# A 16-bit compare laid out in pairs, one multiplication moved between engines, shorter score steps and a shorter general path

**Trace summary.** How to read it: one execution, slowest core, us unless ns; L and a number is a source line. 1 busy time by engine, 2 the same in 40 slices (tenths; PEclk the granted TensorE clock), 3 DMA queues, 4 the chain that set the end, 5 groups by cost and what they waited for, 6 DMA issues and landing times. The chain is left out here.

```text
span 2448.8 us, 36792 instructions
## 1 busy us (share of the span) xinstructions
PE 2073.5 (85%) x12595; PEld 1676.3 (68%) x12596; DVE 1617.6 (66%) x3601; ACT 1193.3 (49%) x3129; POOL 774.5 (32%) x848
## 2 busy tenths in 40 slices
PE   5999999979999998887877778777777777767799
PEld 4999999944646447887766767676767676754445
DVE  4999999900000004998688989898989898973200
ACT  4999999900000004886455555454545454543300
POOL 3000000000000000000377777777777777750000
PEclk7999999989999998999899999999999998987799
DMA  4345455588787973753445454545454545440586
GB/s 104 108 148 152 126 162 157 154 296 278 269 301 226 337 247 74 131 113 63 126 139 165 140 164 140 165 139 166 138 166 139 166 138 165 140 131 28 178 302 202
DMA packets 450148, 409.17 MB, mean 167 GB/s; under 512 B 185866, under 2 KB 359796, under 8 KB 449946
## 3 DMA queue, kind: packets, MB, share of 16 engines
q1 hardware_dynamic: 406132, 298.75, 40.3%
q0 software_dynamic: 38656, 106.27, 14.8%
q10 hardware_dynamic: 5158, 1.61, 0.3%
HBM read 275.48 MB, written 110.58 MB: 158 GB/s over the span
## 5 line engine op out<-in xcount | busy, mean ns | idle before, releaser
L1637 POOL DMA_INDIRECT l_kv_rows<-rows_kv,src_i x784 | 746.5, 952 | 264.8 <-issue 216.4
L1838 PE MATMUL psum<-w_onehot,w_lo_weighted 128*128 128x225 f32 (+4 forms) x1960 | 368.2, 338 | 28.0 <-DVE w_onehot L1732 27.9
L1838 PEld LDWEIGHTS psum<-w_onehot,w_lo_weighted 128*128 128x128 f32 x1960 | 343.3, 205 | 53.3 <-DVE w_onehot L1732 46.5
L745 PE MATMUL psum<-w_onehot,w_lo_weighted 128*128 128x225 f32 (+4 forms) x1960 | 340.5, 320 | 4.5 <-DVE w_onehot L718 4.5
L1732 DVE TENSOR_SCALAR w_onehot<-psum,blk_key 128x225 f32<-128x225 f32 (+4 forms) x980 | 341.8, 394 | 0.0
L1087 PE MATMUL psum<-l_dense_in,l_h_rows 128*128 128x512 f32 (+2 forms) x870 | 340.8, 538 | 0.0
L745 PEld LDWEIGHTS psum<-w_onehot,w_lo_weighted 128*128 128x128 f32 x1960 | 320.2, 191 | 8.0 <-DVE w_onehot L718 4.6
L1673 ACT ACTIVATE w_lo_weighted<-w_lo,blk_w 128x128 f32<-128x128 bf16 x980 | 308.6, 395 | 0.0
L1822 PE MATMUL psum<-l_messages_exps,l_onehot 128*64 128x136 f32 x1568 | 205.1, 284 | 116.3 <-DVE l_messages_exps L1789 116.2
L1131 DVE TENSOR_TENSOR l_layer_out<-psum,dinv_bcast 128x512 f32<-128x512 f32 (+2 forms) x21 | 13.1, 624 | 419.3 <-PE psum L1087 396.6
L765 ACT ACTIVATE w_lo_weighted<-w_lo,blk_w 128x128 f32<-128x128 bf16 x882 | 275.2, 406 | 20.9 <-DVE w_lo L711 19.6
(11 more groups left out here) (286 smaller groups left out, 2774.8 us busy)
## 6 DMA issues: line engine op xcount, KB each, us to landing
l_dense_in<-dense_w SPq DMA_DIRECT2D x87, 1280.0 KB, 6.5
dense_w<-w_columns SPq DMA_DIRECT2D x25, 1600.0 KB, 8.6
dense_w<-w_columns SPq DMA_DIRECT2D x12, 3200.0 KB, 12.8
counts<-w_count_columns SPq DMA_DIRECT2D x25, 800.0 KB, 5.2
l_dense_in<-dense_w SPq DMA_DIRECT2D x18, 960.0 KB, 5.0
l_dense_in_early<-dense_w SPq DMA_DIRECT2D x13, 1280.0 KB, 7.2
l_kv_rows<-rows_kv,src_i POOLq DMA_INDIRECT x784
l_dense_in<-dense_w SPq DMA_DIRECT2D x17, 452.5 KB, 3.7
```

What stands on the lines that cost most here:

```text
L745: last = nc.tensor.matmul(A_PS[p % 2][:, j % 2, a:a + n], LW[:, k, t, :], OH[:, k, o:o + n], start=(t == 0), stop=(t == TB - 1), skip_grou ...
L1637: pool.indirect_dma_start(out=KV[:, k, t, :], out_offset=None, in_=t_kv, in_offset=bass.IndirectOffsetOnAxis(ap=srcI[:, g, t:t + 1], axis= ...
L1838: last = nc.tensor.matmul(B_PS[j % 2][:, a:a + n], BLW[:, j % SL, t, :], BOH[:, j % SL, o:o + n], start=(t == 0), stop=(t == TB - 1), skip ...
```

**Starting point.**

| | before |
|---|---|
| median of 3 runs | 2443.16 us (2437.85 to 2443.53) |
| the profiled execution's own time | 2450.54 us |
| its span | 2448.8 us |
| busy: PE / PE weight load / DVE / ACT / POOL | 85% / 68% / 66% / 49% / 32% |
| mean granted TensorE clock | 0.939 |

**Reference program.**

```python
def _L0_gnn_ref(x, edge_index, edge_weight, W0, b0, W1, b1, W2, b2):
    ...
    def _gcn_conv(x, row, col, norm, W, b):
        h = x @ W
        msg = norm[:, None] * h[row]
        out = jax.ops.segment_sum(msg, col, num_segments=x.shape[0])
        return out + b

def _L1_gnn_ref(node_states, edges, kernel, kernel_attention):
    ...
    logits = jax.nn.leaky_relu((e_feat @ kernel_attention)[:, 0], negative_slope=0.2)
    scores = jnp.exp(jnp.clip(logits, -2.0, 2.0))
    denom = jax.ops.segment_sum(scores, src, num_segments=n_nodes)
    alpha = scores / denom[src]
    out = jax.ops.segment_sum(h[dst] * alpha[:, None], src, num_segments=n_nodes)
```

**Patch.** The low bits `LO` are stored twice, side by side, and the compare in `build` runs over pairs of neighbours, so that the last dimension of both inputs has stride one. VectorE makes the fifth weighted tile in every block, ScalarE four in every block. In the score stage the last columns beyond node 3125 are no longer computed. In the general path and its siblings, several branches on the same register are merged into one for each engine, and TensorE's 25 unrolled pieces become a loop over two.

```diff
-        LO = sb("blk_src_lo", [P, TB, NBK], FP16)
+        LO = sb("blk_src_lo", [P, TB, NBK, 2], FP16)
...
-                        copy(to, ps[i % 4][:, 0:n * rows].rearrange("p (t g) -> p t g", t=n)).then_inc(done, 1)
+                        at = ps[i % 4][:, 0:n * rows].rearrange("p (t g) -> p t g", t=n)
+                        if len(to.shape) == 4:
+                            at = at[:, :, :, None].to_broadcast([P, n, rows, 2])
+                        copy(to, at).then_inc(done, 1)
...
-                            shape = [P, TB, P]
-                            V.tensor_tensor(LB[:, k, :, :], iota128[:, None, :].to_broadcast(shape),
-                                            LO[:, :, j:j + 1].to_broadcast(shape), ALU.is_equal).then_inc(s_lb, 1)
-                            if j % 2:
-
-                                dve.wait_ge(s_lb, j + 1)
-                                V.tensor_scalar(LW[:, k, TB - 1, :], LB[:, k, TB - 1, :], weights[:, TB - 1, j:j + 1], None, ALU.mult)
+                            shape = [P, TB, P // 2, 2]
+                            V.tensor_tensor(LB[:, k, :, :].rearrange("p t (l two) -> p t l two", two=2),
+                                            iota128.rearrange("p (l two) -> p l two", two=2)[:, None, :, :].to_broadcast(shape),
+                                            LO[:, :, j, None, :].to_broadcast(shape), ALU.is_equal).then_inc(s_lb, 1)
+                            dve.wait_ge(s_lb, j + 1)
+                            V.tensor_scalar(LW[:, k, TB - 1, :], LB[:, k, TB - 1, :], weights[:, TB - 1, j:j + 1], None, ALU.mult)
...
-                            for t in range(TB - j % 2):
+                            for t in range(TB - 1):
...
-                with pe.If(R > 1), pe.Fori(0, R - 1) as r:
...
-                with pe.If(R > 1):
+                with pe.If(R > 1):
+                    with pe.Fori(0, R - 1) as r:
...
+                            piece(0, n * NB + 1, n * NB + 1)
+                            with pe.Fori(0, NB // 2) as i:
+                                piece(1, n * NB + i * 2 + 2, n * NB + i * 2 + 1)
+                                piece(0, n * NB + i * 2 + 3, n * NB + i * 2 + 2)
...
+                def width(i):
+                    b, b0_, n = steps[i]
+                    return min(n * P, N - b0_ * P) if n == 13 else n * P
...
-                            q, m = i % 2, n * P
+                            q, m = i % 2, width(i)
...
+                        V.memset(SM[:, :, N - 12 * P:13 * P], 0.0).then_inc(d_zero, 1)
...
-                                            LO[:, :, j:j + 1].to_broadcast(shape), ALU.is_equal).then_inc(b_lb, 1)
+                                            LO[:, :, j, 0:1].to_broadcast(shape), ALU.is_equal).then_inc(b_lb, 1)
```

More of the change, by code:

```diff
@@ L289, in block_group @@
             def block_group(r, a, h):
-                return [r[:, h, t * P:(t + 1) * P] for t in range(TB)], HB, a[:, :, h * HB:(h + 1) * HB], TB
+                to = a[:, :, h * HB:(h + 1) * HB, :] if len(a.shape) == 4 else a[:, :, h * HB:(h + 1) * HB]
+                return [r[:, h, t * P:(t + 1) * P] for t in range(TB)], HB, to, TB
             groups = [block_group(r, a, h) for r, a in ((c_w, WC), (c_lo, LO), (c_hi, HI), (c_dl, DL), (c_w3, W3C)) for h in range(2)]
@@ L898, in sp_part @@
                                 sp.dma_start(o, i).then_inc(g_wld, 16)
[L899 to L913, removed]
+                    with sp.Fori(0, R - 1) as r:
+                        with sp.Fori(0, NG) as g:
+                            n = r * NG + g
+                            sp.wait_ge(opened, r + 1)
+                            sp.sem_inc(g_go, 1)
+                            b = sp.value_load(basei[0:1, bass.ds(g, 1)], min_val=0, max_val=LAST)
+                            sp.wait_ge(g_free, n + 1)
+                            sp.sem_inc(g_go, 1)
+                            sp.dma_start(ST[:, :, :], dense[:, :, bass.ds(b, W)]).then_inc(g_ld, 16)
+                            sp.wait_ge(f_add, n * NB + NB + 1)
+                            sp.sem_inc(g_go, 1)
+                            sp.dma_start(dense[:, :, bass.ds(b, W)], ST[:, :, :]).then_inc(g_st, 16)
+                            sp.wait_ge(g_st, n * 16 + 16)
+                            sp.sem_inc(g_free, 1)
                     if degrees:
@@ L943, in dve_part @@
                     dve.wait_ge(g_set, 4)
[L944 to L978, removed]
@@ L979, in dve_part, with add @@
-                with dve.If(R > 1):
+                    with dve.Fori(0, R - 1) as r:
+                        round_setup(dve, [upd, opened], r)
+                        with dve.Fori(0, NG) as g:
+                            n = r * NG + g
+                            tiles = lambda a: a.rearrange("p g t -> p (g t)")
+                            at = bass.ds(g, 1)
+                            shape = [P, TILES, W]
+                            V.tensor_tensor(OHD[:], iota64[:, None, :].to_broadcast(shape),
+                                            tiles(relc[:, at, :])[:, :, None].to_broadcast(shape), ALU.is_equal).then_inc(f_eq, 1)
+                            dve.wait_ge(f_eq, n + 1)
+                            V.tensor_tensor(OHW[:], OHD[:], tiles(GW[:, at, :])[:, :, None].to_broadcast(shape), ALU.mult).then_inc(f_oh, 1)
+                            V.tensor_tensor(LOH[:], iota400[:, None, 0:P].to_broadcast([P, TILES, P]),
+                                            tiles(GP[:, 0, at, :])[:, :, None].to_broadcast([P, TILES, P]), ALU.is_equal).then_inc(f_oh, 1)
+                            dve.wait_ge(f_oh, n * 2 + 2)
+                            if degrees:
+                                b = dve.value_load(basei[0:1, at], min_val=0, max_val=LAST)
+                                dve.wait_ge(f_dmm, n + 1)
+                                dve.wait_ge(f_dev, n + 1)
+                                V.tensor_tensor(DINV[:, bass.ds(b, W)], DINV[:, bass.ds(b, W)], ps[0][:, 0:W], ALU.add).then_inc(f_dev, 1)
+                            def add(h):
+                                dve.wait_ge(f_mm, n * NB + h + 1)
+                                if h == 0:
+                                    dve.wait_ge(g_ld, n * 16 + 16)
+                                V.tensor_tensor(ST[:, h, :], ST[:, h, :], ps[1 + h % 2][:, 0:W], ALU.add).then_inc(f_add, 1)
+                            for h in range(NB):
+                                V.tensor_scalar(M8[:, h % 2, :], tiles(GP[:, 1, at, :]), float(h), None, ALU.is_equal).then_inc(f_m8, 1)
+                                dve.wait_ge(f_m8, n * NB + h + 1)
+                                if h >= 2:
+                                    dve.wait_ge(f_mm, n * NB + h - 1)
+                                V.tensor_tensor(OHH[:, h % 2, :, :], OHW[:], M8[:, h % 2, :, None].to_broadcast(shape), ALU.mult).then_inc(f_hh, 1)
+                                if h:
+                                    add(h - 1)
+                            add(NB - 1)
@@ L1007, in pe_part, with piece @@
-                with pe.If(R > 1):
+                with pe.If(R > 1):
+                    with pe.Fori(0, R - 1) as r:
+                        with pe.Fori(0, NG) as g:
+                            n = r * NG + g
+                            pe.wait_ge(f_oh, n * 2 + 2)
+                            if degrees:
+                                pe.wait_ge(f_dev, n + 1)
+                                for t in range(TILES):
+                                    last = nc.tensor.matmul(ps[0][:, 0:W], ones[:], OHW[:, t, :], start=(t == 0), stop=(t == TILES - 1))
+                                last.then_inc(f_dmm, 1)
+                            def piece(q, made, added):
+                                pe.wait_ge(f_hh, made)
+                                pe.wait_ge(f_add, added)
+                                for t in range(TILES):
+                                    last = nc.tensor.matmul(ps[1 + q][:, 0:W], LOH[:, t, :], OHH[:, q, t, :],
+                                                            start=(t == 0), stop=(t == TILES - 1))
+                                last.then_inc(f_mm, 1)
+                            if degrees:
+                                pe.wait_ge(f_dev, n + 2)
+                            piece(0, n * NB + 1, n * NB + 1)
+                            with pe.Fori(0, NB // 2) as i:
+                                piece(1, n * NB + i * 2 + 2, n * NB + i * 2 + 1)
+                                piece(0, n * NB + i * 2 + 3, n * NB + i * 2 + 2)
@@ new lines, in s_act, with stage, body @@
+                    with act.Fori(0, R - 1) as r:
+                        with act.Fori(0, G_PAIRS) as i:
+                            n = r * G_PAIRS + i
+                            act.wait_ge(opened, r + 1)
+                            def stage(s):
+                                act.wait_ge(s_gp[s], n + 1)
+                                g = bass.ds(4 * i + 2 * s, 2)
```

(169 more changed lines are left out.)

285 lines of the change are left out of this document (48 added, 237 removed).

**After the run.**

| | before | after |
|---|---|---|
| median of 3 runs | 2443.16 us | 2418.34 us (2411.38 to 2419.54) |
| span of the profiled execution | 2448.8 us | 2416.6 us |
| busy: PE / PE weight load / DVE / ACT / POOL | 85 / 68 / 66 / 49 / 32% | 85 / 69 / 66 / 48 / 32% |

The account below looks back on a forecast made before the run. The prediction took VectorE to bound the building, with TensorE next in line and capping the gain. Building 11, score steps 4 and borders 4 us summed to 19 us, so 2424 us, between 2408 and 2434.

Parts of the forecast that it names:

- The compare would go at two elements a step, 0.33 us less: Building of the first weighted matrix: VectorE's compare with paired 16-bit inputs saves some 0.33 us a block, 0.66 us a pair.
- The second multiplication in a pair costs VectorE 0.32 us: Building of the weighted matrix: the fifth multiplication in every block costs VectorE 0.32 us more for a pair.
- ScalarE's loss of one multiplication in nine takes 0.31 us off it: Building of the weighted matrix: ScalarE does one of nine multiplications in a pair less, about 0.31 us.
- TensorE sets the pace once VectorE is relieved: Building of the weighted matrix: VectorE gains about 0.34 us a pair, then TensorE, with unchanged work, sets the pace.
- TensorE had 2.4% idle, so the building gains at most 10 to 11 us: Building of the weighted matrix: TensorE's 2.4% idle over some 410 us caps the gain at 10 to 11 us.
- The pace of a pair: Building of the weighted matrix: a pair of blocks was taken to need near 4.17 us before the change.
- The score steps save 3.8 us: Score stage: 24 steps shrink from 1664 to 1589 elements in two VectorE operations, 3.8 us less.
- A single jump and shorter code give 1 us at each of four borders: Borders between stages, where the skipped general path is branched over: an estimated 1 us less at each of four, 4 us.
- The strongest way to a slower kernel, the compare staying at 0.82 us, 2466 us: Building: pair layout leaves the compare unchanged, VectorE carries 31 us more, less 8 us elsewhere: 2466 us; slower given 0.05.

**Why the prediction held, and where its terms were off.**

The main cause of the measured gain is VectorE's paired compare in the building of the weighted matrix. Before, VectorE was the engine without slack: 98.85 us busy of 100. The compare fell from 820 to 491 ns for 196 blocks, VectorE fell behind TensorE as the limit, and the building shrank from 416.5 to 398.2 us. With the compare alone put back to one element a step, that stage took 447.1 us and the kernel 2463.25 us, against 2418.34 us changed and 2443.16 us before; its price of 31 us for the second multiplication is in that. With the building's changes alone put into the kernel before, the stage took 398.2 us and the kernel 2426.76 us, 13.6 us less than the kernel before beside it (8 to 18 us by the interval). The rest of the gain is 6.3 and 3.7 us at two borders and 3.6 us in the scores, less 1.9 and 3.4 us in two stretches that became longer.

- **The compare would go at two elements a step, 0.33 us less.** Right: 0.329 us less. What the Trainium skill says in "VectorE: DVE Perf Modes", section "What auto-detection actually checks", is that two results a cycle come if every tensor is 16-bit with step 1 or -1; the three tensors here are, in the changed form, and the trace agrees. Before, one input had step 0 in its last dimension, at 820 ns.
- **The second multiplication in a pair costs VectorE 0.32 us.** Right: with the old compare and this multiplication the building took 30.6 us more than before, 0.31 us a pair.
- **ScalarE's loss of one multiplication in nine takes 0.31 us off it.** Right in size (2.77 us for nine, 2.45 for eight) and of no use: with the paired compare but ScalarE at nine multiplications a pair, the kernel took 2418.83 us. The prediction did not count a gain for it.
- **TensorE sets the pace once VectorE is relieved.** Right: with one of its 15 products of a block left out, the building took 385.7 us instead of 398.2 and the kernel 2410.75 us.
- **TensorE had 2.4% idle, so the building gains at most 10 to 11 us.** Wrong in size, and the largest miss of the sum: it gained 18.3 us (2.42% of 410 us is 9.9 us, and the sum took 11). The failed step is that TensorE's matmul busy time of 97.58 us was taken as work that leaves 2.4% of room. The rows of one form, between 100 and 450 us, before and then after:

```profile
L745 PE MATMUL psum<-w_onehot,w_lo_weighted 128*128 128x225 f32 x656 | 151.9, 353 | 0.0
L752 PEld LDWEIGHTS psum<-w_onehot,w_lo 128*128 128x128 bf16 x820 | 72.3, 103 | 16.7 <-ACT w_count_columns L780 11.9
```

```profile
L748 PE MATMUL psum<-w_onehot,w_lo_weighted 128*128 128x225 f32 x689 | 159.6, 353 | 0.0
L755 PEld LDWEIGHTS psum<-w_onehot,w_lo 128*128 128x128 bf16 x864 | 81.3, 106 | 2.0
```

  One such product has a record of 353 ns in both kernels, while a product of any form starts every 139 ns before (2526 in 350 us) and every 132 ns after (2653). So the records overlap (their ends are modelled), and a short wait of TensorE hides under the record that is still running. The weight loads show it: they idle 16.7 us for the count products before, 11.9 of it behind ScalarE's eviction, and 2.0 us after. Between 300 and 400 us they were busy 94.59 us before. Of the building's 416.5 us that leaves 22.5 us at most, and 18.3 came: afterwards they were busy 98.91 us. The row that the prediction quoted held this better number beside the one it used. The Trainium skill says in "Perfetto Trace Analysis", section "Identifying the Most-Contended Engine", that matmul busy time is no good measure of how close TensorE is to its limit, and that LDWEIGHTS busy is one to use instead; this trace agrees, with 97.58 against 94.59 us. The pace of a pair was too low as well, 4.17 us in place of the measured 4.27.
- **The score steps save 3.8 us.** Right: 3.6 us (183.8 to 180.2). The two kernels with the old steps took 183.8 and 184.0 us there, the six with the shorter ones 180.1 to 180.7.
- **A single jump and shorter code give 1 us at each of four borders.** Wrong in size and place: 6.3 us at the first, 3.7 us at the last, and no gain at the others. Both gains belong to TensorE: with its part of the general path alone as before, the first products started 8.1 us after the loads instead of 1.7, the last border took 5.7 us instead of 2.2, and the kernel took 2423.16 us (an interval that overlaps the changed kernel's, so the starts decide and not the time). And both come from the length of the code jumped over: with the single branch kept but the 25 pieces unrolled again, the products started 7.9 us after the loads, and the last border took 5.4 us. Against them stand the 1.9 us at the end of the third layer and the 3.4 us behind the first, so the net is 4.7 us: close to the 4 us of the sum, and by luck.
- **The strongest way to a slower kernel, the compare staying at 0.82 us, 2466 us.** It did not come about, but the run that restores the old compare measured 2463.25 us: the price was right.

The sum of 2424 us was 5.7 us above the measured 2418.34. In the traces the building came out 7.3 us better than forecast, and the rest near its forecast only because gains and losses at the borders cancelled. So the order of limits was right, VectorE first and TensorE next, while the total owes part of its closeness to luck. The stages add up to 26.6 us and the medians show about 25; setup and third layer, which the change leaves alone, differed by 3 to 4 us each between the profiled executions, so the last 2 us can't be placed.

The 3.4 us behind the first layer go with TensorE's granted clock. In the eight kernels traced, that stretch took 33.5 us at a mean granted clock of 0.90 (two kernels), 35.1 to 35.2 us at 0.85 (three) and 36.8 to 36.9 us at 0.81 (three). Each of the three groups holds kernels with the looped and with the unrolled general path, so the loop does not decide it. There is one trace of each kernel, so it is open whether anything in the change set it, or chance.

**What to carry to other kernels.**

Ask TensorE's room of its weight-load time in a window, not of its matmul busy time: here a stage with 97.6% matmul busy time still became 4.4% shorter. When three engines are within a few per cent of each other, relieving the one without idle time pays only until the next; the engine that a wait names (here ScalarE's eviction) need not be the one that is late. A compare against a broadcast value in 16 bits can be brought from one to two elements a step by storing the value twice, at the price of a copy twice as wide in the setup; and code that is never run, but jumped over, deserves a loop, though the loop had a price of 1.9 us elsewhere here.

**What the runs showed of the hardware.**

- A compare of 640 16-bit elements on VectorE took 820 ns with one input repeated by a step of 0 in the last dimension, and 491 ns with both inputs in neighbouring pairs.
- The same products on TensorE, between the first layer's last product and the first score step, kept it busy 27.89 us at a mean granted clock of 0.90 and 31.25 us at 0.81. Such a mean is a mix of its two levels, 2.4 GHz (1.00) and 1.2 GHz (0.50).
- Jumping over TensorE's unrolled general path (25 pieces of 8 products in each copy) cost 6 us at a border where the looped form did not; the number of branches made no difference (8.1 us with two, 7.9 us with one, 1.7 us with one and the loop). The Trainium skill, "Runtime: NRT & Kernel Launch", section "Instruction fetch mechanics", says that a taken branch to a target outside the current two pages forces a fetch by DMA before execution goes on; the runs agree in direction, but no row names the fetch.
- Shorter code in one place may lengthen another: the ending of the third layer took 20.4 to 22.7 us in the four kernels with the looped form, and 18.4 to 18.7 us in the four with the unrolled form, though none of its own code differs between the changed kernel and the two with TensorE's part put back. The granted clock there was 0.55 to 0.59 in all eight. What grew is a pause of TensorE in the middle of its 50 products there, which is put down to issue (before, then after):

```profile
2216.77 7.00 PE L2106 MATMUL psum<-ident,l_accT_z 128*128 128x8 f32 x32 [1.28 <-issue]
```

```profile
2186.35 8.92 PE L2112 MATMUL psum<-ident,l_accT_z 128*128 128x8 f32 x41 [3.66 <-issue]
```

  Its cause was not tested.
